# Graph attention and routed experts: the last norms, the routing and the shared expert as one tile-by-tile stage

## The edit

The stages from the second layer's node update to the shared expert become one block, `Head`. Each engine's program is a fixed interleaving. The norms run in twelve rounds: a round takes tile s through the node update, tile s-1 through `ln1`, tile s-2 through the output norm and tile s-3 through the norm ahead of the experts and the transposes. Each round is cut in two halves. The first eight halves stand ahead of the shared expert; the rest are put one by one between the thirds of the shared expert's tiles (gate product, up product, down product). Behind the last half, pieces of the routing and of the pair tables take the halves' place on VectorE, in the generator `tables`.

The norms use sums taken along by VectorE's and ScalarE's accumulating outputs; the reciprocal root is an exponential of a logarithm on ScalarE followed by one Newton step on GpSimd. The shared expert reads the transposed tiles that the router made. The pairs are placed by products of one-hot matrices on TensorE, summed in PSUM, instead of by indirect DMAs. Buffers lie in parts of a few large regions (`Arena`), and the shared expert's weights are loaded during the second layer's softmax. The routed experts' program is unchanged but for where its buffers lie.

```diff
+        edge_logits(nc, K, 1, A)
+    K.W = sb("expert_weights", [P, SLOTS, SLOT], F32)
+    K.shared_in = ctx.enter_context(stage_semaphore(nc, "shared_weights_in"))
+    free = K.W[:, 1:SLOTS, :].rearrange("p s n -> p (s n)")
+    K.acc = Arena(free[:, 2 * SLOT - NT * ROW - TAIL:]).take([P, NT, ROW])
+    segment_softmax(nc, K, 1, Arena(free), lambda sp: shared_weights(sp, K, A))
+    aggregate(nc, K, 1, Arena(free))
...
+class Head:
...
+    def halves(self, piece, first, last):
+        for p in range(first, last):
+            piece(p // 2, p % 2)
...
+    def gpsimd(self, pool):
...
+        for s in range(ROUNDS):
+            pool.wait_ge(self.roots_near, s + 1)
+            v, r, t = self.ssq[:, s, :], self.r[:, s, :], self.t[:, s, :]
+            step(pool.tensor_scalar(v, v, 1.0 / DM, LN_EPS, ALU.mult, ALU.add))
+            step(pool.tensor_tensor(t, r, r, ALU.mult))
+            step(pool.tensor_tensor(t, t, v, ALU.mult))
+            step(pool.tensor_scalar(t, t, -0.5, 1.5, ALU.mult, ALU.add))
+            step(pool.tensor_tensor(r, r, t, ALU.mult))
+            if s >= 2:
+                step(pool.tensor_tensor(self.shift[:, s - 2:s - 1], self.r[:, s, 2:3], self.less[:, 2, s - 2:s - 1],
+                                        ALU.mult))
+            pool.sem_inc(self.roots_made, 1)
+        pool.wait_ge(self.pairs_made, 1)
+        pool.wait_ge(self.xn_out[0], 16 * (NT // 2 + 1))
+        pool.wait_ge(self.xn_out[1], 16 * (NT // 2))
+        for k in range(2):
+            pool.indirect_dma_start(K.xe[:, k, :], None, K.xn_tab,
+                                    bass.IndirectOffsetOnAxis(ap=K.pairs[:, k, 0:1], axis=0)).then_inc(K.rows_in[k], 16)
...
+    def pe(self, pe):
...
+        def half(s, second):
+            if second and 0 <= s - 3 < NT:
+                turn(s - 3)
+                if s - 3 == NT - 1:
+                    logits(s - 3)
+            elif not second and 0 <= s - 4 < NT:
+                logits(s - 4)
...
+        def sum_pairs(t):
+            pe.wait_ge(self.onehots_made, t + 1)
+            m = P if t < NT - 1 else NLAST
+            for q in range(TOPE):
+                last = pe.matmul(self.psP, self.lane_oh[0:m, t % OH_SLOTS, q, :], self.vals[0:m, t % OH_SLOTS, q, :],
+                                 start=(t == 0 and q == 0), stop=(t == NT - 1 and q == TOPE - 1))
+            last.then_inc(self.pairs_summed, 1)
+        def sum_pairs_beside(p):
+            if p in PAIRS_AT:
+                for t in range(2):
+                    sum_pairs(2 * PAIRS_AT.index(p) + t)
...
+        self.halves(half, 0, 2 * LEAD)
+        for p in range(3 * NT):
+            if p <= FRONT:
+                half((2 * LEAD + p) // 2, (2 * LEAD + p) % 2)
+            if p == COUNT_AT:
+                count()
+            sum_pairs_beside(p)
+            i = p // 3
+            if p % 3 == 0:
+                gate(i)
+                if i > 0:
+                    turn_act(i - 1)
+            elif p % 3 == 1:
+                up(i)
+            elif i > 0:
+                down(i - 1)
+        turn_act(NT - 1)
+        down(NT - 1)
...
+    def act(self, act):
...
+        def square(t, i):
+            n = next(squares)
+            act.wait_ge(self.mean_made[i], t + 1)
+            if n >= 2:
+                act.wait_ge(self.squares_made, n - 1)
+            act.activation(self.junk[:, n % 2, :], K.h[:, t, :], ACT.Square, bias=self.less[:, i, t:t + 1],
+                           accum_out=self.ssq[:, t + i, i:i + 1]).then_inc(self.squares_made, 1)
+        def half(s, second):
+            if not second:
+                if 0 <= s + 1 < NT:
+                    low(s + 1)
+                if 0 <= s - 3 < NT:
+                    normalise(s - 3)
+                if 0 <= s < NT:
+                    square(s, 0)
+                return
+            if 0 <= s - 2 < NT:
+                square(s - 2, 2)
+            if 0 <= s - 1 < NT:
+                square(s - 1, 1)
+            if 0 <= s < ROUNDS:
+                roots(s)
+            if 0 <= s - 3 < NT:
+                take_x(s - 3)
+        def roots(s):
+            act.wait_ge(self.squares_made, sum(min(max(s + 1 - i, 0), NT) for i in range(3)))
+            act.activation(self.logs[:, s, :], self.ssq[:, s, :], ACT.Ln, scale=1.0 / DM, bias=self.eps[:, 0:1])\
+               .then_inc(self.logs_made, 1)
+            act.wait_ge(self.logs_made, s + 1)
+            act.activation(self.r[:, s, :], self.logs[:, s, :], ACT.Exp, scale=-0.5).then_inc(self.roots_near, 1)
...
+        act.wait_ge(self.roots_begun, 2)
+        self.halves(half, -2, 2 * LEAD)
+        for p in range(3 * NT):
+            if p <= FRONT:
+                half((2 * LEAD + p) // 2, (2 * LEAD + p) % 2)
+            if p == SCORES_AT:
+                scores()
+            i = p // 3
+            if p % 3 == 0 and i > 0:
+                take_act(i - 1)
+            elif p % 3 == 1:
+                silu(i)
+        take_act(NT - 1)
...
+    def dve(self, dve):
...
+        def normalise(t, i, w, b, accum):
+            dve.wait_ge(self.roots_made, t + i + 1)
+            h = K.h[:, t, :]
+            step(dve.scalar_tensor_tensor(out=h, in0=h, scalar=self.less[:, i, t:t + 1], in1=w[:, :],
+                                          op0=ALU.add, op1=ALU.mult))
+            step(dve.scalar_tensor_tensor(out=h, in0=h, scalar=self.r[:, t + i, i:i + 1], in1=b[:, :],
+                                          op0=ALU.mult, op1=ALU.add, accum_out=accum))
+        def layer_norm(t):
+            normalise(t, 0, K.lnw, K.lnb, self.total[:, 1, t:t + 1])
+            mean(t, 1).then_inc(self.mean_made[1], 1)
...
+        def half(s, second):
+            if not second:
+                if 0 <= s + 1 < NT:
+                    mean_of_heads(s + 1)
+                if 0 <= s < NT:
+                    update(s)
+                return
+            if 0 <= s - 2 < NT:
+                out_norm(s - 2)
+            if 0 <= s - 1 < NT:
+                layer_norm(s - 1)
...
+        self.halves(half, -2, 2)
+        dve.wait_ge(self.rows_in, 64)
+        self.halves(half, 2, 2 * LEAD)
+        tables = self.tables(dve, step)
+        for p in range(3 * NT):
+            if p < FRONT - 1:
+                half((2 * LEAD + p) // 2, (2 * LEAD + p) % 2)
+            elif p > FRONT:
+                next(tables, None)
+            i = p // 3
+            if p % 3 == 0:
+                add_gate_bias(i)
+            elif p % 3 == 1:
+                add_up_bias(i)
+            else:
+                multiply(i)
+                if i > 0:
+                    add_y(i - 1)
+        for _ in tables:
+            pass
+        add_y(NT - 1)
...
+    def tables(self, dve, step):
...
+            token, weight = self.vals[:, k, :, 0:TM], self.vals[:, k, :, TM:2 * TM]
+            step(dve.tensor_tensor(token, wide(tilef, TM), same(it, TM), ALU.is_equal))
+            step(dve.tensor_tensor(weight, token, wide(pw, TM), ALU.mult))
+            step(dve.tensor_tensor(token, token, wide(tokv, TM), ALU.mult))
+            step(dve.tensor_tensor(self.lane_oh[:, k, :, :], wide(lanef, P), same(K.iota_free, P), ALU.is_equal))
+            dve.engine_nop().then_inc(self.onehots_made, 1)
...
+        for t in range(NT):
+            onehots(t)
+            if t % 2:
+                yield
+        dve.wait_ge(self.pairs_summed, NT)
+        step(dve.tensor_scalar(K.pairs[:, :, 0], self.psP[:, 0:TM], K.iota_part[:, 0:1], float(NP), ALU.add, ALU.add))
+        step(dve.tensor_copy(K.pairs[:, :, 1].bitcast(F32), self.psP[:, TM:2 * TM]))
+        dve.engine_nop().then_inc(self.pairs_made, 1)
...
+SCORES_AT = FRONT + 1
+COUNT_AT = FRONT + 5
+PAIRS_AT = tuple(FRONT + 11 + j for j in range(NT // 2))
...
-            if not routed:
-                pool.wait_ge(tables_made, 1)
-                for t in range(NT):
-                    m = P if t < NT - 1 else NLAST
-                    for q in range(TOPE):
-                        pool.indirect_dma_start(K.pair_tab, bass.IndirectOffsetOnAxis(ap=K.pair_at[0:m, q, t:t + 1], axis=0),
-                                                K.pair_of[0:m, q, t, :], None).then_inc(scattered, 16)
-                pool.wait_ge(scattered, 16 * NT * TOPE)
-                pool.dma_start(K.pairs[:, :, :], K.pair_tab.rearrange("(p k) a -> p k a", p=P)).then_inc(pairs_in, 16)
-                pool.wait_ge(pairs_in, 16)
...
+        gnn(nc, K, A, ctx)
         recycle(nc)
-        ffn(nc, K, A, out)
+        ffn_tables(nc, K, ctx)
+        head(nc, K, A)
+        routed_experts(nc, K, A)
+        hand_out(nc, K, out)
...
```

More of the change, by code:

```diff
@@ L87, in __call__, with __init__, take @@
         self.eng.wait_ge(self.sem, self.n)
+class Arena:
+    def __init__(self, region):
+        self.region, self.at = region, 0
+    def take(self, shape, dt=F32):
+        parts, n = shape[0], math.prod(shape[1:])
+        flat = self.region[0:parts, self.at:self.at + n]
+        self.at += n
+        if dt is not F32:
```

(161 more changed lines are left out.)

718 lines of the change are left out of this document (453 added, 265 removed).

## What the kernel has to compute

```python
# end of the second attention layer: out holds the sums over edges, h the nodes
h = layer_norm(elu(out) + h, ln_w[1], ln_b[1])
x = x + layer_norm(h, on_w, on_b)
# expert layer
xt = _layernorm(x)
scores = softmax(xt @ gate_w + gate_b)
s3 = (scores + bias).reshape(T, 8, 2)             # the best 4 of 8 groups, by the sum of their 2 scores
gmask = top_4_groups(s3.sum(-1))
_, idx = top_k(where(gmask, s3, -inf).reshape(T, 16), 4)
w_full = scatter(scores[idx] * 2.5)               # T x 16, zero where not chosen
act = silu(xt @ Wu[e] + bu[e]) * (xt @ Wg[e] + bg[e]) * w_full[:, e]
y = sum_e(act @ Wd[e] + w_full[:, e] * bd[e])
y = y + (silu(xt @ sWu + sbu) * (xt @ sWg + sbg)) @ sWd + sbd
return x + y
```

## Baseline

| what | value |
|---|---|
| time, median of three runs | 2952.34 us (2951.99 to 2953.46) |
| time of the profiled execution | 2951.19 us |
| its span | 2949.5 us |
| TensorE busy | 2448.2 us (83%) |
| VectorE busy | 1854.4 us (63%) |
| ScalarE busy | 1267.1 us (43%) |
| GpSimd busy | 1030.9 us (35%) |
| last edge sum added to `acc` | about 1728.2 us from the span's start |
| first routed product starts | 2140.75 us |

### Profiler output for the unedited kernel

The page is one execution under the profiler, slowest core; times in us unless marked ns, Lnnn a source line. Parts: engine busy times, 40 slices in busy tenths (PEclk is TensorE's granted clock), DMA queues, the critical chain, the costliest instruction groups (busy, mean ns, idle before and its releaser), DMA issues. The chain is left out here.

```text
span 2949.5 us, 49637 instructions
## 1 busy us (share of the span) xinstructions
PE 2448.2 (83%) x8560; PEld 1360.7 (46%) x8561; DVE 1854.4 (63%) x7099; ACT 1267.1 (43%) x4233; POOL 1030.9 (35%) x1203
## 2 busy tenths in 40 slices
PE   4998999579954989999489940559889999999995
PEld 2554555245532545555255520525445555555552
DVE  5888999879986559999779989352212222222221
ACT  1008999568862009999478854200000000000000
POOL 0105666367732015666277716032012111111210
PEclk9999999789986999999799975569999999999997
DMA  4007888378842017888288940321172354244223
GB/s 144 25 26 257 264 267 264 112 249 305 305 144 86 28 66 254 263 265 263 72 293 305 306 139 23 137 104 55 37 262 46 75 159 141 43 130 119 53 43 74
DMA packets 139488, 457.30 MB, mean 155 GB/s; under 512 B 21169, under 2 KB 45138, under 8 KB 139342
## 3 DMA queue, kind: packets, MB, share of 16 engines
q0 software_dynamic: 70976, 329.00, 35.9%
q1 hardware_dynamic: 68450, 127.65, 13.1%
HBM read 422.16 MB, written 38.40 MB: 156 GB/s over the span
## 5 line engine op out<-in xcount | busy, mean ns | idle before, releaser
L929 POOL DMA_INDIRECT lg_hse<-hs_table,src_columns x368 | 354.4, 963 | 445.9 <-POOLq L786 302.5
L1283 PE MATMUL ag_ps<-ag_msg,ag_oh 128*128 128x388 f32 x1472 | 485.2, 493 | 24.2 <-ACT ag_msg L1298 24.2
L1027 PE MATMUL lg_ps<-hd_parts,lg_ohT 128*128 x2208 | 439.2, 329 | 48.5 <-ACT lg_ohT L1075 27.2
L1298 ACT ACTIVATE ag_msg<-ag_hse,logits 128x96 f32<-128x96 f32 x1472 | 411.1, 364 | 97.1 <-DMA ag_hse<-hs_table,src_columns 88.8
L929 POOL DMA_INDIRECT ag_hse<-hs_table,src_columns x368 | 366.4, 996 | 172.4 <-issue 108.7
L1127 DVE CUSTOM_DVE_ANT_0 lg_tt<-lg_tt,lg_arow 128x96 f32<-128x96 f32 x2208 | 409.4, 249 | 0.0
L1283 PEld LDWEIGHTS ag_ps<-ag_msg,ag_oh 128*128 128x128 f32 x1472 | 282.0, 192 | 226.9 <-issue 29.9
L1027 PEld LDWEIGHTS lg_ps<-hd_parts,lg_ohT 128*128 128x128 bf16 x2208 | 208.7, 97 | 308.3 <-issue 191.8
L2027 ACT ACTIVATE routed_su<-routed_su 128x512 f32<-128x512 f32 x46 | 29.0, 631 | 706.5 <-DVE routed_su L2071 706.5
L1031 PE MATMUL lg_ps<-lg_hse,ident 128*128 128x388 f32 x736 | 300.7, 490 | 0.0
L1945 PE MATMUL routed_psG<-Wg,routed_xT 128*128 x552 | 251.1, 605 | 11.6 <-DMA bias_rows<-in_L_ffn_bd_dram 5.9
(11 more groups left out here) (362 smaller groups left out, 3434.4 us busy)
## 6 DMA issues: line engine op xcount, KB each, us to landing
lg_dstrow<-sorted_dst SPq DMA_DIRECT2D x184, 128.0 KB, 4.8
Wu<-in_L_ffn_Wu_dram SPq DMA_DIRECT2D x9, 1536.0 KB, 10.7
Wg<-in_L_ffn_Wg_dram SPq DMA_DIRECT2D x9, 1536.0 KB, 14.2
Wd<-in_L_ffn_Wd_dram SPq DMA_DIRECT2D x9, 1536.0 KB, 17.2
hs_table<-proj_row SPq DMA_DIRECT2D x20, 388.0 KB, 2.3
lg_hse<-hs_table,src_columns POOLq DMA_INDIRECT x368, 5.1
ag_hse<-hs_table,src_columns POOLq DMA_INDIRECT x368, 4.6
Wd<-in_L_gnn_Wdst_dram SPq DMA_DIRECT2D x2, 2304.0 KB, 8.5
```

The source lines that it names most:

```text
L929: self.pool.indirect_dma_start(self.hse[:, k, j, :], None, self.K.hs_tab, bass.IndirectOffsetOnAxis(ap=self.K.srccol[:, 2 * n + j:2 * n + ...
L1027: last = pe.matmul(ps[q][j][:, a, 0:HW], ohT[:, k % ONEHOT_SLOTS, j * P:(j + 1) * P], K.hdp[:, bass.ds(b, 1), part_, a * HW:(a + 1) * HW], ...
L1283: last = pe.matmul(ps[k][:, a, 0:HW], oh[:, k, j, :], msg[:, k, j, a * HW:(a + 1) * HW], start=(j == 0), stop=(j == 1))
L1298: last = act.activation(msg[:, k, 1, at:at + HD], hse[:, k, 1, at:at + HD], ACT.Copy, scale=K.lg[:, bass.ds(n, 1), H + h:H + h + 1].rearra ...
```

## On the chip

Run time went down by 2.6%.

The kernel takes 2876.1 us (2873.05 to 2876.63) against 2952.16 us before, a ratio of 0.9741 (95% interval 0.9727 to 0.9756): 76 us faster. The forecast was 2826 us in a range from 2792 to 2872, so the time lies just above the range, and the gain is six tenths of the 126 us forecast.

A forecast was written before the change was run, and what follows sets the result against it. VectorE's work was to set the new stage, with waits on top. Front 40 us, thirty thirds 225 and hand-over 20 sum to 285 instead of 412.6, about 127 less: likeliest 2826 us, range 2792 to 2872.

The forecast's parts named there:

- What bounded the kernel: Before the first routed product: 412.6 us, one stage after another; only the shared expert's 166.4 us bound by TensorE.
- the 33.7 us of tables: Tables before the change: VectorE and TensorE largely wait for each other, at a granted clock near 0.5.
- VectorE's work: From edge sums to first routed product: sets the new stage, about 200 us against TensorE's 160 plus transposes and logits.
- 57 us for tables and routing: VectorE's work on tables and routing before the change, about 57 us; one-hot operations may add 20.
- The front and the hand-over: Four rounds ahead of the shared expert at 40 us; last one-hots, first gather and hand-over at 20 us.
- the thirty products (thirds of tiles) of the shared expert: Shared expert's thirty thirds of tiles at 7.5 us each, where the product alone takes 5.31; 225 us together.
- Table loads: ScalarE may reload a function table at 1.28 us each time silu, logarithm and exponential alternate.
- The way to slower: Fixed-order queues stall each other, TensorE at clock 0.5: stretch 468 us, kernel near 3008 us; slower by over 0.2%: 0.04.

## Afterwards

### Why the prediction was right in direction and 50 us short of the time

**Main cause of the measured outcome.** The kernel became 76 us faster mostly because VectorE's norms, routing and tables no longer stand wholly ahead of the shared expert's products. More than half of it comes from the routing and tables: with the norms put ahead of the products again and only routing and tables left beside them the kernel took 2888.6 us, with these put ahead too 2927.8 us, a difference of 39.2 us. These 2927.8 us, with nothing beside the products, are 24.4 us less than before: what the norms passed tile by tile, the placing by products and the missing barriers give together; they were not tried one by one. The norms beside the products gave only 12.5 us. They would have given far more, had ScalarE's copy of the transposed tile not stood behind squares, logarithm and exponential that it does not need: with that copy moved to the front of its half round, and nothing else, the kernel took 2821.45 us, 54.7 us less than after the change.

**What bounded the kernel: right in the main.** The forecast said that before the change norms, routing and tables left TensorE idle for long stretches, and that only the shared expert's part was TensorE's. With nothing beside them the shared expert's products take 161.5 us with TensorE busy 160.77. One reading was off: in the 33.7 us of tables the two engines were said largely to wait for each other, at a clock near 0.5, while the trace before the change has VectorE busy 27.24 us there and the clock at 0.70. No term of the sum rests on it.

**VectorE's work: right in size, but it did not set the stage.** The forecast estimated it at about 200 us for the whole stretch from the end of the edge sums to the first routed product, and said that it sets the new stage; the trace shows 188.3 us busy in 335.2. (Its 57 us for tables and routing before the change were 52.2 by the rows.) While the rounds of norms ran beside the products, VectorE was busy only 72.5 of 168.1 us. Order in the queues set the pace there, not the work of an engine.

**The front and the hand-over: near.** The four rounds of norms ahead of the shared expert were forecast at 40 us and took 45.5; the last one-hots, the first gather and the hand-over were forecast at 20 us and took 18.1.

**The step that failed: the thirty products (thirds of tiles) of the shared expert at 7.5 us each, 225 us.** They took 271.6 us, 46.6 more. All of the excess lies in the 16 products that had rounds of norms beside them: 168.1 us, or 10.5 each. The other 14, with routing and tables, took 103.5 us, or 7.4 each. The forecast did count waits between the engines and table loads, but spread them as 2.2 us a third and did not read the order of ScalarE's program. There the copy out of PSUM of the tile that TensorE had transposed, which TensorE needs within one third, stood behind work for other tiles that itself waited for VectorE. TensorE lost 44.4 us to it over the stretch. Behind each longer wait it lost more: the three products of the ten tiles took 180.0 us against 165.3 with the copy moved to the front. With it there, the 16 products took 122.4 us, 7.7 each; front, products and hand-over took 38.6, 221.6 and 18.4 us against the forecast 40, 225 and 20, and the whole kernel came within 5 us of the forecast 2826.

The copy ran only when all that stood ahead of it in ScalarE's queue had run, though its input was ready nine microseconds earlier. The Trainium skill, in "TensorE: Matmul & The Clock Gate", the table at its head, has ScalarE's queue as strictly first in, first out; the trace agrees.

**Table loads: right as a fear, smaller than the order.** The forecast said that ScalarE may reload a table at 1.28 us whenever functions alternate. The twelve rounds loaded 24 tables for their roots, one for each logarithm and one for the exponential right behind it; ten more loads in the stretch served other functions. With both functions replaced by a straight line, which needs no loads, the stretch fell by 33.7 us, against 30.8 us of loads. The Trainium skill, "ScalarE: Activation LUTs", in its rules for kernel authors, names one set that holds exponential and logarithm, for one load instead of two; in this kernel the trace shows both loads in every round. That this set would bring those 30 us was not tried.

**The way to slower: its mechanism was there, in small.** As the strongest way to a slower kernel the forecast named queues in fixed order that stall each other, with TensorE at the low clock behind the waits and 13.6 us for a product and its wait. Such queues did stall each other, and TensorE did start slow after the longer stalls, with a granted clock of 0.82 while the rounds ran beside the products, where the shared expert before had 0.96. But a product took 10.5 us there, waits included, not 13.6.

**What stays open.** The 14 products with routing and tables beside them took 103.5 us, and moving the copy left them at 99.2 us; TensorE waits 9.6 us of that for VectorE's choice of the experts. Whether the one-hot products place the pairs faster than the scatters did was not tried alone: before, the scatters ran beside the shared expert, and GpSimd had 89.6 us of work in the stretch; after, it has 20.2.

### What to carry to other kernels

When stages are interleaved in fixed programs, take each engine's program and ask of every instruction that feeds the busiest engine what stands ahead of it in the same queue and what that waits for; a ready copy behind work for other tiles cost 54.7 us here, over four times what the interleaving of the norms had brought. Put such a copy first, then the work whose result is needed latest. And price work beside a busy engine by the waits and the work that it adds there, not by the idle time of the engine that does it: routing and tables beside the products saved 75.4 us ahead of them and cost 35.4 us in them (196.9 against 161.5), of which 16.9 us are TensorE's added work and 18.5 its waits.

### What the runs showed of the hardware

- VectorE's multiplications by the norm weights took 2204 ns a tile on average before the change, with GpSimd adding rows beside most of them; after it a pass that adds and multiplies takes 1009 to 1019 ns with GpSimd's work on rows gone. The trace before the change shows both lengths by itself: 2.44 us while GpSimd's additions run, the last of which end at 1833.35 us, and 0.96 us for the multiplication at 1835.19. That these rows of GpSimd's are the reason was not tried by itself. The groups, then two lines of VectorE's timeline, are from the norm stage of the kernel before:

```profile
L225 DVE TENSOR_TENSOR h<-h,ln_w 128x768 f32<-128x768 f32 x10 | 21.6, 2204 | 0.7 <-ACT h L261 0.6
...
L280 POOL TENSOR_TENSOR h<-h,ln_b 128x768 f32<-128x768 f32 x6 | 14.9, 2508 | 59.8 <-DVE h L225 59.8
...
1790.27 2.44 DVE L225 TENSOR_TENSOR h<-h,ln_w 128x768 f32<-128x768 f32 x1
...
1835.19 0.96 DVE L225 TENSOR_TENSOR h<-h,on_w 128x768 f32<-128x768 f32 x1
```

- Sums taken along by an instruction are cheap but not free: ScalarE's squares are followed by an instruction of 0.19 us that reads the sum, VectorE's passes by one of 0.08 us.
- Two reductions over the same 2560 elements differ by the order of reading: 2.81 us along the rows, 4.41 us across them (VectorE's timeline after the change):

```profile
1974.77 2.81 DVE L2046 TENSOR_REDUCE logits<-expert_weights 128x160 f32<-128x2560 f32 x1
1977.50 4.41 DVE L2047 TENSOR_REDUCE logits<-expert_weights 128x160 f32<-128x2560 f32 x1
```
